# Late output tiles of a mixture-of-experts stage: summed in SBUF by VectorE and stored, in place of accumulating transfers

**Profile.** How to read it: one execution, slowest core, us unless ns; L and a number is a source line. 1 busy time by engine, 2 the same in 40 slices (tenths; PEclk the granted TensorE clock), 3 DMA queues, 4 the chain that set the end, 5 groups by cost and what they waited for, 6 DMA issues and landing times.

```text
span 707.7 us, 16279 instructions
## 1 busy us (share of the span) xinstructions
PE 643.4 (91%) x4646; PEld 594.4 (84%) x4646; DVE 505.0 (71%) x1569; ACT 347.9 (49%) x1076; POOL 440.5 (62%) x487
## 2 busy tenths in 40 slices
PE   3799999999998598988988888999999999999994
PEld 2788888888887487777777788999999999999993
DVE  3798998998986698888888655666666656666551
ACT  1677777777775010110111254666666666666551
POOL 6535545446460127887888753777877777777724
PEclk9999999999998699999999999999999999999997
DMA  3294232322322134454454528898898888888697
GB/s 115 58 306 124 80 98 79 93 75 84 101 62 60 57 92 130 155 163 139 146 169 128 177 80 184 154 169 140 140 140 142 136 137 137 138 138 137 108 202 104
DMA packets 76747, 89.88 MB, mean 127 GB/s; under 512 B 10768, under 2 KB 70800, under 8 KB 76176
## 3 DMA queue, kind: packets, MB, share of 16 engines
q0 software_dynamic: 25728, 34.42, 28.3%
q1 hardware_dynamic: 50960, 54.71, 27.8%
HBM read 45.63 MB, written 47.65 MB: 132 GB/s over the span
## 4 chain that ended last, share of the span: by engine, by line
PE 60%; DMA 11%; POOL 10%; DVE 9%; issue 5%; ACT 3%; SPq 0%; POOLq 0%; DVEq 0%; ACTq 0%
PE bank L1437 6%; PE bank L1356 5%; POOL routed_rows L707 5%; PE bank L1357 5%; PE bank L1358 5%; PE bank L1413 4%; PE bank L1573 4%; PE bank L1603 3%; DMA scratch<-in_ctx_t 3%; DMA out_x<-routed_sum 3%; PE bank L1451 3%; PE bank L1420 2%; PE bank L1383 2%; PE bank L1408 2%; POOL rstd L691 2%
## 5 line engine op out<-in xcount | busy, mean ns | idle before, releaser
L753 POOL DMA_INDIRECT routed_sum<-scratch x75 | 116.7, 1555 | 36.3 <-ACT scratch L915 17.3
L707 POOL DMA_INDIRECT routed_rows<-scratch,slots x96 | 97.6, 1016 | 33.1 <-issue 33.1
L1187 DVE SCALAR_TENSOR_TENSOR scratch<-scratch,bank 128x176 f32<-128x176 f32 x112 | 44.6, 398 | 86.5 <-ACT scratch L891 85.7
L1356 PE MATMUL bank<-wu_hi,xT_hi 128*128 (+1 forms) x288 | 94.2, 327 | 0.6 <-DVE xT_lo L1248 0.6
L1357 PE MATMUL bank<-wu_lo,xT_hi 128*128 (+1 forms) x288 | 93.4, 324 | 0.0
L1358 PE MATMUL bank<-wu_hi,xT_lo 128*128 (+1 forms) x288 | 93.0, 323 | 0.0
L891 ACT ACTIVATE scratch<-bank 128x176 f32<-128x176 f32 x144 | 45.9, 319 | 92.8 <-PE bank L1358 92.1
L827 ACT ACTIVATE scratch<-bank,nmax 128x128 f32<-128x128 f32 x256 | 72.0, 391 | 18.1 <-DVE nmax L1029 17.8
L1537 PE MATMUL bank<-ident,scratch 128*128 128x128 f32 x576 | 71.7, 279 | 4.9 <-DVE scratch L1133 4.8
L1537 PEld LDWEIGHTS bank<-ident,scratch 128*128 128x128 f32 x576 | 67.0, 192 | 6.5 <-issue 5.7
L753 POOL DMA_INDIRECT out_x<-scratch x37 | 57.5, 1554 | 14.2 <-ACT scratch L915 5.5
(11 more groups left out here) (187 smaller groups left out, 1786.3 us busy)
## 6 DMA issues: line engine op xcount, KB each, us to landing
scratch<-routed_rows SPq DMA_DIRECT2D x112, 136.5 KB, 3.2
scratch<-in_w_up SPq DMA_DIRECT2D x16, 396.0 KB, 3.3
scratch<-in_w_dn SPq DMA_DIRECT2D x16, 288.0 KB, 3.9
routed_sum<-pad_row SPq DMA_DIRECT2D x2, 2176.0 KB, 11.7
scratch<-in_x SPq DMA_DIRECT2D x32, 128.0 KB, 2.1
out_x<-routed_sum POOLq DMA_DIRECT2D x8, 512.0 KB, 9.6
scratch<-in_ctx_t SPq DMA_DIRECT2D x16, 192.0 KB, 3.2
routed_rows<-pad_row SPq DMA_DIRECT2D x17, 136.5 KB, 4.5
```

Of the source, the lines that this page charges most:

```text
L707: g.indirect_dma_start(xs, bass.IndirectOffsetOnAxis(ap=slots[:, t.r * 8 + k:t.r * 8 + k + 1], axis=0), rows[t.r], None).then_inc(x_scatte ...
L753: g.indirect_dma_start(targets[b % ARRAYS], bass.IndirectOffsetOnAxis(ap=ids, axis=0), y_out[u.x % Y_BUFS], None, compute_op=ALU.add).then ...
L1356: mm(out_ap, s_hi, m_hi, start=first, stop=False, skip_group_check=True)
```

**Timings so far.**

| what | before |
|---|---|
| time, median of 3 (lowest to highest) | 710.83 us (710.4 to 711.38) |
| time of the profiled execution; its span | 709.48 us; 707.7 us |
| busy over the span: PE, DVE, ACT, POOL | 643.4, 505.0, 347.9, 440.5 us |
| 600 to 646 us: PE, DVE busy; DMA share, rate | 46.00, 28.70 of 46 us; 0.84, 137 GB/s |
| 672 to 693 us: PE, DVE, POOL busy; DMA share, rate | 21.00, 10.31, 6.45 of 21 us; 1.01, 199 GB/s |
| 693 to 707.7 us: PE, DVE, POOL busy; DMA share, rate | 4.49, 2.00, 7.79 of 14.7 us; 0.68, 83 GB/s |

**Reference program.**

```python
x = x + ffn(layernorm(x))     # ffn: 16 experts, the top 6 of each token, and a shared one of double width
for each expert e: acc = acc + c_e[:, None] * swiglu(x, w13_e, w2_e)
out = acc + swiglu(x, sw13, sw2)
```

**Patch.** Transfers now merge only the rows of the seven early tiles, in two parts (three tiles and four). For each of the nine late tiles SyncE loads three tiles (the output's partial result and the tile's rows of both arrays of sums) into SBUF, VectorE adds them, then adds the late result, and SyncE stores the sum plainly. Three sets of load buffers and four buffers for the late result are carved from free scratch. VectorE's additions are put at fixed steps of the unit list. GpSimd's merge waits for the first three summed tiles. The diff, cut to its core:

```diff
-PARTS = 4
+PARTS = 2
+SETS = 3
+Y_LATE = 4
...
@@ SyncE, at its end
+            def load_parts(t):
+
+                i = t.n - EARLY
+                if i >= SETS:
+                    sp.wait_ge(late_added, i - SETS + 1)
+                sp.dma_start(late_base[i], out_heads[t.n]).then_inc(late_loaded[i], 16)
+                for a in range(ARRAYS - 1):
+                    sp.dma_start(late_parts[i % SETS][a], acc_heads[a][t.n]).then_inc(late_loaded[i], 16)
+
+            def store_late(t):
+                sp.wait_ge(late_made, t.n - EARLY + 1)
+                sp.dma_start(out_heads[t.n], late_base[t.n - EARLY]).then_inc(late_stored, 16)
+
+            for i in range(ARRAYS):
+                sp.wait_ge(y_added[i], len(range(i, NBLK, ARRAYS)) * 16)
+            for n in range(EARLY, HS):
+                if n >= EARLY + 2 * SETS:
+                    store_late(tile(n - 2 * SETS))
+                load_parts(tile(n))
+            for n in range(HS - 2 * SETS, HS):
+                store_late(tile(n))
+            sp.wait_ge(late_stored, 16 * LATE)
@@ GpSimd, at its end
             def heads_of(a, part):
-                n = S // PARTS
-                return a.rearrange("(b s) d -> b (s d)", b=B)[:, part * n * D:(part + 1) * n * D]
+                n, last = S // HS, EARLY * (part + 1) // PARTS
+                first = EARLY * part // PARTS
+                return a.rearrange("(b s) d -> b (s d)", b=B)[:, first * n * D:last * n * D]
...
-            pool.wait_ge(y_added[ARRAYS - 1], NBLK // ARRAYS * 16)
+            for i in range(ARRAYS):
+                pool.wait_ge(y_added[i], len(range(i, NBLK, ARRAYS)) * 16)
+            pool.wait_ge(late_added, SETS)
             for i in range(ARRAYS - 1):
-                pool.wait_ge(y_added[i], len(range(i, NBLK, ARRAYS)) * 16)
                 for part in range(PARTS):
                     wait(pool, out_summed[part], 16 * i)
                     add_part(i, part)
-
-            def join_late(t):
-                pool.wait_ge(y_taken, NBLK + t.n + 1)
-                pool.wait_ge(out_summed[t.n * PARTS // HS], 16 * (ARRAYS - 1))
-                g.dma_start(out_heads[t.n], y_late[t.n - EARLY], accum_op=ALU.add).then_inc(y_late_joined, 16)
-
-            for n in range(EARLY, HS):
-                join_late(tile(n))
             for part in range(PARTS):
                 pool.wait_ge(out_summed[part], 16 * (ARRAYS - 1))
-            pool.wait_ge(y_late_joined, 16 * LATE)
@@ ScalarE, take_y
                 if u.tile is not None and u.tile >= EARLY:
-                    dst = y_late[u.tile - EARLY]
+                    i = u.tile - EARLY
+                    dst = y_late[i % Y_LATE]
+                    if i >= Y_LATE:
+                        act.wait_ge(late_made, i - Y_LATE + 1)
@@ VectorE
+            def add_parts(t):
+
+                i = t.n - EARLY
+                dve.wait_ge(late_loaded[i], 16 * ARRAYS)
+                for a in range(ARRAYS - 1):
+                    if a > 0:
+                        dve.wait_ge(late_vec, i * (ARRAYS - 2) + a)
+                    ins = v.tensor_tensor(late_base[i], late_base[i], late_parts[i % SETS][a], ALU.add)
+                    ins.then_inc(late_vec if a < ARRAYS - 2 else late_added, 1)
+
+            def add_y(t):
+                i = t.n - EARLY
+                dve.wait_ge(y_taken, NBLK + t.n + 1)
+                dve.wait_ge(late_added, i + 1)
+                v.tensor_tensor(late_base[i], late_base[i], y_late[i % Y_LATE], ALU.add).then_inc(late_made, 1)
+
+            first_late = NBLK + NS * EARLY
+            parts_at = [6, 7, 8, 9, 10, 11, 13, 15, 17]
+            y_at = [6, 7, 8, 10, 12, 14, 16, 18, 19]
@@ VectorE, at the end of each unit's step
+                for i in range(LATE):
+                    if s == first_late + parts_at[i]:
+                        add_parts(tile(EARLY + i))
+                for i in range(LATE):
+                    if s == first_late + y_at[i]:
+                        add_y(tile(EARLY + i))
```

More of the change, by code:

```diff
@@ L110, in build @@
     out_rows = out.rearrange("b s d -> (b s) d")
+    acc_heads = [a[0:TOKENS, :].rearrange("(b h i) d -> h i b d", b=B, h=HS) for a in accs]
     targets = accs + [out_rows]
@@ L248, in build @@
         y_out = within(z_at, DC * SLOTS * GP, D, Y_BUFS)
-        y_late = (within(0, 2 * (2 * P + 1) + DC * B * HW, D, 3) + within(z_at - 2 * D, 2 * D, D, 2)
-                  + within(z_at + DC * SLOTS * GP, ends_b - z_at - DC * SLOTS * GP, D, LATE - 5))
+        spare = (within(0, 2 * (2 * P + 1) + DC * B * HW, D, 3) + within(z_at - 2 * D, 2 * D, D, 2) + y_out
+                 + within(z_at + DC * SLOTS * GP, CARVED_A - DC * B * PAIRS - z_at - DC * SLOTS * GP, D, 5)
+                 + [lent_end[:, 0:D], lent_end[:, D:2 * D]] + [x_blk[(XS - LATE - i) % AHEAD][:, 0:D] for i in range(1, 4)])
+        late_base = spare[0:LATE]
+        late_parts = [spare[LATE + 2 * i:LATE + 2 * i + 2] for i in range(SETS)]
+        y_late = spare[LATE + 2 * SETS:LATE + 2 * SETS + Y_LATE]
+        assert len(spare) == LATE + 2 * SETS + Y_LATE
         banks = [bank(f"bank{i}") for i in range(8)]
@@ L374, in build @@
         y_taken = sem("y_taken")
+        late_vec = sem("late_vec")
+        late_added = sem("late_added")
+        late_made = sem("late_made")
         out_summed = [sem(f"out_summed{i}") for i in range(PARTS)]
         y_joined = [sem(f"y_joined{i}") for i in range(Y_BUFS)]
-        y_late_joined = sem("y_late_joined")
+        late_stored = sem("late_stored")
         y_added = [sem(f"y_added{i}") for i in range(ARRAYS)]
         x_blk_loaded = [sem(f"x_blk_loaded{i}") for i in range(AHEAD)]
+        late_loaded = [sem(f"late_loaded{i}") for i in range(LATE)]
         def hold(value):
```

**Predicted.** TensorE's work up to the last copy at 698.16 us, beside GpSimd's merge queue, was taken as the bound. 5.1 us won at the end less 2 us for additions gave about 3 us: 710.8 - 3.2 = 707.6 us, range 704.4 to 711.6.

**After the run.** New time over old: 1.0045, so close to no change.

The changed kernel takes 713.93 us (median of 20 runs, 711.74 to 715.8) against 710.69 us of the kernel before (20 runs, 706.18 to 714.07). The ratio is 1.0045, 95% interval 1.0031 to 1.0059: slower by 3.2 us. The profiled execution of the changed kernel took 715.77 us (span 714.0 us), at the slow end of its runs, so the sums of its single times come out above what the medians show.

What follows compares the result with a forecast made beforehand.

Steps and rivals of the forecast that it cites:

- The new end: End of the span: after the last copy only one addition and one plain 128 KB transfer, 5.1 us won.
- The additions: VectorE's order in the late steps: 27 additions of some 0.42 us make TensorE wait, charged at 2 us.
- The transfers hide: DMA: 1.84 MB merged beside 4.7 MB of loads and stores, all ending at about 699 us by estimate.
- The merge's own size: Merge for the seven early tiles: 1.84 MB at 206 GB/s or so takes 9 us, starting near 680 us.
- The rival I named: VectorE, awaiting loads beside the merge, stops TensorE; merge ends late: 6 to 8 us lost, about 713 us; slower: 0.16.

**Why the prediction was wrong.**

The time was forecast at 707.6 us, within 704.4 to 711.6, and faster by 3 us: 5.1 us won at the end, 2 us charged for VectorE's additions, nothing for the transfers (these make 3.1 us, where I took off 3.2 us). It came to 713.93 us, slower by 3.2 us than the 710.69 us of the kernel before.

The main cause: the accumulating transfers that merge the arrays of sums for the seven early tiles run at the same time as the loads that VectorE waits for, and delay them, and TensorE waits behind VectorE. VectorE stood 10.3 us waiting for loads in the changed kernel and 1.5 us with the merge left out, and that kernel took 705.76 us, 4.2 us less than the kernel before. With the merge kept but held until the last tile was summed, the wait was 1.7 us and the late stage (from VectorE's first gated product of the late tiles to the last computing instruction) took 37.3 us in place of 45.5 us; without any merge it took 36.9 us.

- **The new end.** I said that without the nine accumulating transfers of the late tiles only an addition and a store follow the last copy of a result into SBUF, in 4.4 us, worth 5.1 us. That held, and was a little better: from the last copy to the end of the span it is 3.5 us in place of 9.5 us, 6.1 us won. Counted from the last computing instruction, which is now the addition, it is 3.0 us, and the addition's 0.43 us falls to the stage; by that cut the end gives 6.5 us.
- **The additions.** I charged 2 us for 27 additions of 0.42 us in VectorE's order. They measured 0.43 us each. With neither merge nor loads of the arrays of sums the late stage was 0.9 us longer than before (35.8 against 34.9 us), half of what I charged. The 18 loads of the arrays brought it to 2.0 us, but I had counted those loads as hidden: that the 2 us came out is luck in part.
- **"The transfers hide": the step that failed.** I divided bytes by a rate (1.84 MB at 206 GB/s, with 4.7 MB of loads and stores beside it), found that all of it ends near 699 us, and charged nothing. That sum was itself too good: 6.6 MB at 206 GB/s take 32 us, and from 672 us, where the transfers after the last scatter begin, they end near 704 us. But ending in time is not what mattered most. Each set of loads has a deadline, the step at which VectorE adds it, and VectorE holds up TensorE when it is missed. From 685 to 702 us the merge had 57.4% of the DMA engines' time and SyncE's loads and stores 28.1%; with the merge held back they took 53.0% over 685 to 699 us. By estimate from these shares, 17 us of such a stretch delay the loads by 17 x (53.0 - 28.1) / 53.0 = 8.0 us. The measured difference of the stages with and without the merge is 45.5 - 36.9 = 8.6 us. This is a check of the size and no second proof: a late tile also holds back SyncE's next loads, which wait for its buffers, so a part of the lower share is an effect of the delay.
- **The merge's own size.** I took 9 us from its rate in the kernel before. By itself, held back behind the loads, with 1.84 MB in four transfers of which two wait for the other two, it took 11.0 us of all 16 engines and about 18 us of time. That left less room than I had thought.
- **The rival I named** was this one: VectorE waits in its order for loads that share the DMA engines with the merge, and the kernel takes about 713 us. The mechanism came out so, and I had given all slower outcomes a chance of 0.16. That the time came out so, too, is luck in part: I had 6 to 8 us lost against 5 us won, and the stage lost 10.6 us against 6.5 us won. Its other half, a late end of the merge, cost nothing at the end of the changed kernel: by 702 us the merge had moved 1.70 of its 1.84 MB, and the last computing instruction ended only at 710.99 us.
- **The sum of what was shown:** 6.5 us won at the end, against 0.9 us for the additions, 1.1 us for the loads of the arrays and 8.6 us for the overlap with the merge, makes 4.1 us lost. The medians say 3.2 us. The profiled execution was one of the slower ones, which fits the difference but does not prove it.

The Trainium skill, "DMA: Bandwidth & Descriptors", section "Issuing engines are not separate DMA queues", says that transfers started by SyncE, ScalarE or GpSimd run on the same 16 DMA engines and interleave. The trace agrees: SyncE's queue has 28.1% of the engines' time beside GpSimd's, and 53.0% where the merge is held back.

Which property of the merge delays the loads stays open. With its transfers in elements of 1 KB the waits added up to 9.2 us, with 8 KB to 11.9 us, in place of 10.3 us; no kernel tried plain transfers of the same bytes in place of accumulating ones, and none separates the time of the DMA engines from that of the memory behind them.

How much the half clock cost could not be separated, either. TensorE was busy for 5.38 us of the 6.6 us from 695.4 to 702 us, at a mean granted clock of 0.52; at the full clock that work would have taken by estimate some 2.6 us less. But VectorE waited for a load in the same stretch, and over the whole stage the waits grew by 8.8 us with the merge and the stage by 8.6 us, which leaves no sign of a further loss. A warning of this kind stands in the Trainium skill, "TensorE: Matmul & The Clock Gate", section "HAM oscillation — how this bites in real kernels": waits for DMA between bursts of matmuls bring back the slow clock. Here, TensorE's gap of 5.0 us in the changed kernel did so, and one of 3.7 us in the kernel whose merge starts right after the last scatter.

**What to carry to other kernels.**

When a result moves from a queue that nobody waits for to an engine that feeds TensorE, each of its loads becomes a deadline inside the matmul stream. Then ask of other traffic not whether all bytes fit by the end, but what share of the DMA engines is left in each stretch against the share that the loads take undisturbed; here 28% in place of 53%. And look at what stays behind: this change is worth 4.2 us without the merge for the early tiles, and loses 3.2 us with it. Moving the merge behind the loads frees TensorE, but the merge then sets the end: that kernel took 720.71 us.

**What the runs showed of the hardware.**

- SyncE's issue of a 128 KB load of rows of 1 KB took 0.57 to 0.61 us in the kernel without the merge, and up to 3.25 us while the merge ran.
- The loads and stores of this stage, streaming with nothing beside them, used 0.54 to 0.55 of the DMA engines' time at 179 to 186 GB/s (the kernel without the merge from 677 to 692 us, the kernel with the merge held back from 685 to 699 us). The half-used engines could not be read as room for a second stream: with the merge beside them the share rose to 0.91, the rate only to 201 GB/s.
- The accumulating merge in elements of 1 KB needed 14.6 us for a 512 KB transfer, against 8.5 us in elements of 32 KB and 9.6 us in elements of 8 KB, each beside the same loads.
- TensorE's clock after a gap in its work: after 5.0 us without a matmul (691.6 to 696.6 us in the changed kernel) the mean granted clock was 0.52 from 695.4 to 702 us; after a gap of 3.7 us it was 0.50 from 683 to 685 us in the kernel whose merge starts right after the last scatter; after one of 3.4 us it was 0.53 from 693 to 696 us in the kernel with the merge in 8 KB elements. In the kernel with the merge in 1 KB elements, gaps of 1.4 and 1.6 us left it at 1.00, and one of 3.1 us, before 706.1 us, was followed by 0.54 from 706.5 to 708 us.
